# K and Q of the first head in pairs of token tiles, y fetched a tile ahead, finer first output pieces

**Profile.** The page is one execution under the profiler, slowest core; times in us unless marked ns, Lnnn a source line. Parts: engine busy times, 40 slices in busy tenths (PEclk is TensorE's granted clock), DMA queues, the critical chain, the costliest instruction groups (busy, mean ns, idle before and its releaser), DMA issues.

```text
span 1705.8 us, 29447 instructions; the slowest of 8 cores (1703.3 to 1705.8 us)
## 1 busy us (share of the span) xinstructions
PE 1653.5 (97%) x11631; PEld 1053.4 (62%) x11631; DVE 657.6 (39%) x1406; ACT 459.9 (27%) x724; POOL 127.5 (7%) x245
## 2 busy tenths in 40 slices
PE   3899999999999999999999999999999999999997
PEld 2656666666666666665445555555555557888854
DVE  5946565655655656562662111111111110121135
ACT  3744444444444444444222111111111110000012
POOL 0000000000000000000000000000000021111100
PEclk9999999999999999999999999999999999999999
DMA  9832222222131313034338544454545477555557
GB/s 240 242 56 51 51 38 51 38 39 50 26 63 26 63 26 51 1 62 112 148 125 153 87 87 87 87 92 82 94 80 91 82 126 123 91 93 90 91 142 232
DMA packets 44065, 152.13 MB, mean 89 GB/s; under 512 B 5136, under 2 KB 6288, under 8 KB 39312
## 3 DMA queue, kind: packets, MB, share of 16 engines
q0 software_dynamic: 34704, 102.81, 35.5%
q1 hardware_dynamic: 9216, 47.33, 8.5%
HBM read 238.24 MB, written 14.68 MB: 148 GB/s over the span
## 4 chain that ended last, share of the span: by engine, by line
PE 91%; DVE 4%; issue 2%; DMA 1%; ACT 1%; DVEq 0%; ACTq 0%; SPq 0%
PE psum L359 91%; DVE st L389 2%; DMA xin<-x_l 1%; PE psum L364 1%; DMA b_yb<-y_d 0%; DVE psum L638 0%; DVE b_xb L956 0%; ACT mv L372 0%; DVE mv L391 0%; ACT b_h1b L425 0%; DVEq L1338 0%; DVE b_yb L1225 0%; DVE mv L376 0%; ACT b_yb L1219 0%; ACT b_h1T L453 0%
## 5 line engine op out<-in xcount | busy, mean ns | idle before, releaser
L359 PE MATMUL psum<-b_h2T,b_fw 128*128 128x384 bf16 (+1 forms) x2752 | 521.1, 352 | 0.0
L359 PEld LDWEIGHTS psum<-b_h2T,b_fw 128*128 128x128 bf16 x2752 | 269.2, 98 | 251.1
L359 PE MATMUL psum<-b_h1T,b_wb 128*128 128x512 bf16 (+1 forms) x1536 | 387.1, 370 | 0.4 <-DVE b_Bb L557 0.4
L645 ACT ACTIVATE b_P<-psum 128x512 bf16<-128x512 f32 (+1 forms) x368 | 217.9, 592 | 382.6 <-DVE psum L638 312.1
L638 DVE TENSOR_TENSOR psum<-psum,b_Bb 128x512 f32<-128x512 f32 (+2 forms) x480 | 236.3, 511 | 133.0 <-PE psum L359 130.2
L359 PE MATMUL psum<-b_wb,b_h1T 128*128 128x256 bf16 x2048 | 271.2, 274 | 0.0
L359 PE MATMUL psum<-b_wd,b_hdn 128*128 128x256 bf16 (+1 forms) x2200 | 268.5, 285 | 0.0
L359 PEld LDWEIGHTS psum<-b_wd,b_hdn 128*128 128x128 bf16 x2200 | 215.3, 98 | 53.2
L1046 DVE SCALAR_TENSOR_TENSOR b_hdn<-psum,cf,b_sg 128x512 bf16<-128x512 f32 (+1 forms) x88 | 60.2, 684 | 463.3 <-PE psum L359 462.0
L359 PEld LDWEIGHTS psum<-b_wb,b_h1T 128*128 128x128 bf16 x2048 | 193.6, 98 | 28.9
L359 PEld LDWEIGHTS psum<-b_h1T,b_wb 128*128 128x128 bf16 x1536 | 141.2, 98 | 105.1 <-issue 0.8
(11 more groups left out here) (84 smaller groups left out, 856.4 us busy)
## 6 DMA issues: line engine op xcount, KB each, us to landing
b_fw<-wg_d POOLq DMA_DIRECT2D x43, 512.0 KB, 5.3
b_fw<-wu_d POOLq DMA_DIRECT2D x43, 512.0 KB, 6.1
b_wd<-wd_d POOLq DMA_DIRECT2D x66, 256.0 KB, 3.7
xin<-x_l SPq DMA_DIRECT2D x15, 1024.0 KB, 7.8
b_wb<-wv_d POOLq DMA_DIRECT2D x16, 512.0 KB, 7.2
b_wb<-wk_d POOLq DMA_DIRECT2D x16, 512.0 KB, 5.9
b_wb<-wq_d POOLq DMA_DIRECT2D x16, 512.0 KB, 5.2
b_xb<-x_l SPq DMA_DIRECT2D x7, 1024.0 KB, 5.3
```

Source lines behind the costliest of these rows:

```text
L359: return self.q.do("T", lambda e: e.matmul(out, lhsT, rhs, start=start, stop=stop, skip_group_check=True), waits, tok)
L645: te = self.q.do("S", lambda e: e.activation(p[:, 0:128 * n], self.bank(b, 128 * n), ACT.Exp, scale=CSC), [ta, self.av_tok.get(gi - PRING)])
```

**Timings so far.**

| what | value |
|---|---|
| time, median of 3 (lowest to highest) | 1708.99 us (1708.89 to 1710.48) |
| profiled execution: its time, its span | 1707.6 us, 1705.8 us |
| spans of cores 0, 2, 4, 6 (9 tiles) | 1703.7, 1704.7, 1703.3, 1703.3 us |
| spans of cores 1, 3, 5, 7 (16 tiles) | 1703.3, 1705.7, 1704.8, 1705.8 us |
| TensorE matmul, busy | 1653.5 us (97%) |
| VectorE, ScalarE, GpSimd, busy | 657.6, 459.9, 127.5 us |
| granted TensorE clock, cores | 0.996 to 0.998 |

**Task.**

```
x = x + layernorm(attn(layernorm(x)))     # 4 x 2048 tokens, width 2048
x = x + layernorm(ffn(layernorm(x)))
attn: q, k, v = x @ w.T, 16 heads of 128; scores causal, softmax;
      out = (softmax @ v) * sigmoid(q @ gate_w.T + gate_b); out @ o_w.T
ffn:  silu(x @ gate_w.T * gate_s) * (x @ up_w.T * up_s), 5632 wide;
      (that @ down_w.T) * down_s
```

**Change tried.** K and Q of head 0 are made two tiles at a time. The budget per tile may grow to one and a half of its size when work was not available. V runs one tile closer to the transposes from a tile `mid` on. The prologue after the last tile loses one V block. In the last pass three y buffers turn round: tiles 0 to 2 are fetched after their own matmuls, later ones once the outputs of three tiles before are stored. The last tile's first output piece of 512 columns becomes two of 256.

```diff
--- before.py
+++ after.py
@@ -246,8 +246,7 @@
         self.f = [sb(f"f{i}", [128, 512], F32, a)
                   for i, a in enumerate(r.F_AT)]
         self.yb = [sb(f"yb{i}", [128, D], F32, r.HDN + HROW * 2 * i)
-                   for i in range(r.NQ - 1)]
-        self.yb.append(self.yb[0])
+                   for i in range(3)]
@@ -487,8 +486,8 @@
         self.tok[kind + "_ev", h] = ev
         yield n * 128
-    def gen_k(self, h, c):
-        t0, n = self.r.KGROUPS[c]
+    def gen_k(self, h, c, groups=None):
+        t0, n = (groups or self.r.KGROUPS)[c]
         dst = self.kT[h % 2]
         yield from self.proj("k", h, t0, n, dst, 128 * t0)
         km = self.k["km"][h % 2]
@@ -496,8 +495,8 @@
             km[:, 1 + c:2 + c], dst[:, 128 * t0:128 * (t0 + n)], AXX,
             apply_absolute_value=True), [self.tok["k_ev", h]])
-    def gen_q(self, h, c):
-        a, n = self.r.GROUPS[c]
+    def gen_q(self, h, c, groups=None):
+        a, n = (groups or self.r.GROUPS)[c]
         yield from self.proj("q", h, self.r.Q0 + a, n, self.qT[h % 2], 128 * a)
     def gen_v(self, g, t0, n):
@@ -525,9 +524,9 @@
         self.tok["v_ev", g] = ev
         yield 256
-    def gen_max(self, h):
-
-        km, nk = self.k["km"][h % 2], len(self.r.KGROUPS)
+    def gen_max(self, h, nk=None):
+
+        km, nk = self.k["km"][h % 2], nk or len(self.r.KGROUPS)
         self.tok["kmax", h] = self.q.do("V", lambda e: e.reduce_max(
             km[:, 0:1], km[:, 1:1 + nk], AXX), [self.tok["km", h]])
         yield 0
@@ -829,12 +828,14 @@
                 else:
                     self.cast([self.x_in[t]])
+        kg = [(t, min(2, r.NK - t)) for t in range(0, r.NK, 2)]
+        qg = [(t, min(2, r.NQ - t)) for t in range(0, r.NQ, 2)]
+
         def chain():
-            gens = [(a + n - 1, 0, c) for c, (a, n) in enumerate(r.KGROUPS)]
-            gens += [(r.Q0 + a + n - 1, 1, c)
-                     for c, (a, n) in enumerate(r.GROUPS)]
+            gens = [(a + n - 1, 0, c) for c, (a, n) in enumerate(kg)]
+            gens += [(r.Q0 + a + n - 1, 1, c) for c, (a, n) in enumerate(qg)]
             for last, kind, c in sorted(gens):
-                g = (self.gen_q if kind else self.gen_k)(0, c)
+                g = self.gen_q(0, c, qg) if kind else self.gen_k(0, c, kg)
                 while self.seen_tile < last:
                     yield 0
                 yield from g
@@ -843,6 +844,7 @@
         work = chain()
         per = 128 * KC * (r.NK + r.NQ) // r.NK
         debt = 0
+        mid = r.NK - 2 if r.Q0 == 0 else r.NK // 2
         weights(0)
         self.x_stats(0)
         self.x_norm(0)
@@ -868,14 +870,16 @@
                         v[:, :, 128:129], 2.0))())
                 continue
             self.seen_tile = t - 1
-            for x in self.gen_v(0, t - 2, 1) if t > 1 else ():
-                pass
+            for v in ([] if t < 2 else [t - 2] if t < mid else
+                      [t - 2, t - 1] if t == mid else [t - 1]):
+                for x in self.gen_v(0, v, 1):
+                    pass
             if t + 2 < r.NK:
                 self.x_norm(t + 2)
             if t + 2 == r.NK - 1:
                 q.do("S", lambda e: e.activation(
                     k["mv"][2][:, 7:8], k["mv"][2][:, 6:7], ACT.Exp))
-            debt = min(debt + per, per)
+            debt = min(debt + per, 3 * per // 2)
             while debt > 0:
                 x = next(work, None)
                 if x is None or x == 0:
@@ -884,9 +888,7 @@
         self.seen_tile = r.NK - 1
         for x in work:
             pass
-        for x in self.gen_v(0, r.NK - 2, 1):
-            pass
-        for g in [self.gen_max(0)] + [self.gen_abs(0, c) for c in range(ng)]:
+        for g in [self.gen_max(0, len(kg))] + [self.gen_abs(0, c) for c in range(ng)]:
             for x in g:
                 pass
         for x in self.gen_v(0, r.NK - 1, 1):
@@ -1158,7 +1160,7 @@
                 self.k["std"][:, t, dc, :], self.ffo[:, t, dc, :]))(), [ev])
     def load_y(self, t, waits):
-        self.y_in[t] = self.q.dma("Y", self.yb[t][:, :], self.d["y2"][t],
+        self.y_in[t] = self.q.dma("Y", self.yb[t % 3][:, :], self.d["y2"][t],
                                   [self.spill[t]] + waits)
     def last_pass(self, bank0):
@@ -1178,12 +1180,12 @@
                                  [:, 0:cut],
                                  i == 0, i == ITN - 1, w, tok=(i == ITN - 1))
                 tks.append((b, tk))
-            if t < r.NQ - 1:
+            if t < 3:
                 self.load_y(t, [tk])
+            if 3 <= t + 1 < r.NQ:
+                self.load_y(t + 1, self.out[t - 2])
             if t > 0:
                 self.finish(t - 1, tp, [1024, 1024])
-            if t == 1:
-                self.load_y(r.NQ - 1, self.out[0])
             f, mv, st = self.f[t % 2], self.k["mv"][t % 4], self.k["std"]
             for h, (b, tk) in enumerate(tks):
                 c = slice(cut * h, cut * h + cut)
@@ -1206,12 +1208,12 @@
                 ALU.mult, ALU.add))(), [tn])
         q.put("Y", lambda e: e.nop(), [(s, s.val) for s in q.lanes["GD"]],
               None, 0)
-        self.finish(r.NQ - 1, tp, [512, 512, 512, 512])
+        self.finish(r.NQ - 1, tp, [256, 256, 512, 512, 512])
     def finish(self, t, t2, pieces):
         q = self.q
-        mv, yb, f = self.k["mv"][t % 4], self.yb[t], self.f[t % 2]
+        mv, yb, f = self.k["mv"][t % 4], self.yb[t % 3], self.f[t % 2]
         v = (lambda x: x.rearrange("p (a b) -> p a b", b=256))
         self.out[t] = []
         o = 0
@@ -1281,7 +1283,7 @@
     k["st"] = [sb(f"st{i}", [128, 24], F32) for i in range(2)]
     k["mv"] = [sb(f"mv{i}", [128, 8], F32) for i in range(4)]
     k["m3"] = [sb(f"m3{i}", [128, 8], F32) for i in range(2)]
-    k["km"] = [sb(f"km{i}", [128, 8], F32) for i in range(2)]
+    k["km"] = [sb(f"km{i}", [128, 16], F32) for i in range(2)]
     k["rc"] = [sb(f"rc{i}", [128, 4], F32) for i in range(2)]
     k["mr"] = sb("mr", [128, 9], F32)
     k["ds2"] = sb("ds2", [128, 512], F32)
```

**After the run.** The edit hardly moved the run time (+0.39%).

The changed kernel is slower: ratio to the kernel before 1.0039, 95% interval 1.0021 to 1.0058. With 1709.16 us before that is some 1715.8 us, or 6.7 us more. Four of its six executions, in which one half of the chip ran at a lower granted clock (0.82 to 0.93), are left out; the two others took 1713.31 and 1719.08 us. Measured again in ten executions, beside the last of the experiments, it was 1.0027 (1.0017 to 1.0037), 1713.54 against 1709.72 us, or 3.8 us more: that it is slower is sure, by how much is less so.

The account below looks back on a forecast made before the run. TensorE was taken to bound most of the kernel (97% of the span). Nine-tile cores, 5 us later at the start less 1.7 at the end (+3.3), set the time, some 1.8 us later: forecast 1710.8 us, range 1705.3 to 1714.0.

Parts of the forecast that it names:

- +3.3 us: Nine-tile cores, whole span: 5 us later at the start, less 1.7 at the end, from 1703.3-1704.7 to 1706.6-1708.
- drop by 2.4 us: Sixteen-tile cores, whole span: net -0.7 us at the start and -1.7 at the end, to about 1703.4.
- +1.8 us: Whole kernel: the nine-tile cores set the time, some 1.8 us later than now.
- less 1.7 at the end: End of every core: y fetched a tile ahead removes VectorE's late finish, about 1.7 us off.
- The mechanism at the start: Prologue: TensorE, working in order, idles for late Q weights with 8 matmuls queued ahead of tile 3's transposes.
- The +5 us: Start of nine-tile cores: 7 - 0.6 - 2.7 + 1.3, so 5 us later.
- 7 us of idle: Core 4's start: TensorE idles some 7 us after the K pair, until the Q weights land at 40.4.
- 0.6 us that was there already: Core 4's start: TensorE idle of 0.6 us already there in the kernel before, subtracted from the new idle.
- 2.7 us of later idle time: Core 4 before the attention: about 2.7 us of later TensorE idle can be filled in return.
- slow restart: Start, after the idle: TensorE restarts slowly (16 transposes 1.87 us early, 1.05 later), some 1.3 us.
- forecast net of a stall against shorter tails: Sixteen-tile start: 2.3 us stall, delay about 4 by tile 15, some 4.7 us moved out of the tail; net -0.7.
- The other way out: Start and end: Q weights land early, only shorter tails (3.5 to 4.7 us) and end count, about 1704.5; faster 0.2.

Follow-up runs that it names:

- the last of the experiments: The whole change with the first K and Q pairs held back and the y fetch queued behind the stores: 1706.36 against 1709.72 us before, ratio 0.9978.
- the end alone: Kernel before plus only y in three buffers fetched a tile ahead and the first output piece as two of 256: 1710.62 against 1708.71 us, ratio 1.001.
- the start alone: Kernel before plus only the prologue part of the change, y fetches and output pieces as before: 1712.24 against 1708.71 us, ratio 1.002.

**Why the prediction was wrong.**

**The main cause.** The change queues the first K and Q pairs so early that TensorE waits, in program order, for weights that have not landed, while transposes behind them are ready. On core 4, a nine-tile core, it waited 3.35 us for the K weights and 2.35 us for the Q weights; the transposes of tile 3, ready at 29.4 us, ran at 42.8, where 31.8 was possible. The nine-tile cores began the attention 6.3 us later (79.3 us in the mean, before 73.0), and their spans grew by 6.5. With only the start of these first pairs held back, pairs and all else kept, they began at 71.7 us and the kernel took 1706.7 us, 0.9991 (0.9981 to 1.0001) of before, where the whole change took 1.0027 (1.0017 to 1.0037) and, in the first comparison, 1.0039 (1.0021 to 1.0058).

**Where the sum went wrong.** The prediction gave the nine-tile cores +3.3 us: 5 later at the start, 1.7 less at the end. In the profile they took 6.5 us more: 6.3 at the start and 0.2 at the end. So 1.9 us of the shortfall are the end's and 1.3 the start's. The sixteen-tile cores were to drop by 2.4 us and did not. The whole was forecast at +1.8 us and measured at +6.7, from two executions 5.8 us apart, and at +3.8 from ten; the second of these lies inside the stated range, but the parts it was added up from were wrong all the same.

**The step that failed is "less 1.7 at the end".** The prediction took the last VectorE work off the wait for y, and stopped there. That part held in kind: from the last matmul to the last VectorE operation the nine-tile cores went from 7.62 to 6.36 us, and core 7, from which the 1.7 was read, gained 1.6. But the stores that follow end the kernel, and they landed 7.14 us after it instead of 5.64, so the end gave +0.2 us (-1.26 + 1.50) on these cores and +0.5 us on the others (-1.48 + 1.97). The cause is the order of SyncE's queue: the fetch of the next y block waits for a store to land, and finished stores stand behind it. The Trainium skill (DMA: Bandwidth & Descriptors, section Anatomy of one DMA) has that a wait on a semaphore is taken by the issuing sequencer, before the transfer is handed on; the trace agrees, with 27.7 us of the last 40 spent by SyncE on waits for stores. In the kernel before these waits took 3.6 us. With the end alone the kernel took 1.001 (0.9999 to 1.002) of before, no gain. With the fetch put behind the stores, and the rest of the change unaltered, the time after the last VectorE operation fell from 7.14 to 5.97 us on the nine-tile cores and from 5.44 to 3.75 us on the others, and the kernel took 1.0013 (1.0003 to 1.0023).

**The mechanism at the start was forecast, the size was short.** The +5 us were worked out on core 4: 7 us of idle, less 0.6 us that was there already, less 2.7 us of later idle time filled in return, plus 1.3 us for the slow restart. Core 4 lost 7.5 us (first scores at 79.03 us, before 71.52). The idle came out near: 5.7 us of waits, and 1.7 us because the K pair between them ran at about half pace (3.57 us instead of 1.91), with 0.25 us there already. The K pair itself also waited for its weights, which the prediction had missed; by the order of the queue that should change little, since the Q weights landed later still, at 41.0 us, but no run separates the two. Two terms were mis-sized. Of the 2.7 us of later idle time only 1.65 was filled (1.07 stayed). And after the stall 8 Q matmuls took 1.87 us (1.04 in stride), the transposes 1.91 (1.06) and V 3.00 (1.91), 2.8 us too much, of which the kernel before already had 0.65 (1.71 us for the same transposes): a restart of 2.1 us instead of 1.3. So the sum is 7.4 - 0.25 - 1.65 + 2.1 = 7.6 us, against 7.5 measured.

**The sixteen-tile cores did not drop out.** They were to gain 0.7 us at the start and 1.7 at the end. Over ten executions their spans grew by 2.1 us in the mean, and in three of the ten one of them was the slowest core. In the profile of the change they began the attention at 106.5 us (before 106.3), in the three other profiles with the same start at 106.7 to 111.1, and with the start alone one of them was the slowest core. Free of the stall, they gain 3 to 5 us: 101.2 us with the first pairs held back, 103.2 with the fetch put behind the stores as well. The forecast net of a stall against shorter tails was too kind to them; the runs do not split it further, since the arrival of V weights differs from run to run (waits of 0 to 5.7 us).

**The other way out** in the prediction, that only the gains count (1704.5 us), is near what the kernel does when both causes are taken away, by holding the first pairs back and putting the fetch behind the stores: 1706.36 us, 0.9978 (0.9968 to 0.9988) of before, and 7.2 us below the whole change measured beside it.

Not tried: holding back K or Q alone, issuing the weights ahead of the x tiles, and the finer output pieces by themselves.

**What to carry to other kernels.**

Work that is queued earlier gains nothing, and delays everything queued behind it, if its operands land later: before moving an instruction up in an in-order engine, look up when each of its loads lands, not only when its data is computed. The same holds for a DMA queue: a fetch that waits for a buffer to be free belongs behind the transfers that are ready (or in another queue, which was not tried here). And follow a gain at the end to the last store, since the kernel ends with that and not with the last computation.

**What the runs showed of the hardware.**

Between the waits for V, K and Q weights on core 4 of the changed kernel, 16 matmuls of 256 columns took 3.57 us twice, where they take 1.91 in stride, and the Q matmuls after the last wait began at the same slow pace, while the granted clock of these stretches reads 1.00, the level of 2.4 GHz. By estimate, 16 x 256 columns in 3.57 us are 1.15 per ns, near the lower level, 1.2 GHz: here the durations show a slow start that the clock column does not. Busy DMA engines do not explain it: from 33 to 36 us their busy share was 1.04 in the kernel before too, and V ran there in 1.91 us. That the clock is the reason is not shown by a run. The Trainium skill (TensorE: Matmul & The Clock Gate, What's actually happening) has these two levels, with the lower one after idle time; the durations agree, the granted clock here does not.

A weight block of 512 KB issued at 18.2 us, among the loads of x, landed at 41.0 us; over the whole kernel such a block took 5 to 7 us in the median. From 18 to 41 us the 16 DMA engines were busy throughout (share 1.01). The kernel before had the same late landing, 23.9 us after the issue at 16.3, but had other work in the queue until then and lost only 0.25 us to it.
